# Edge loops of layers 0 and 3 of a four-layer graph network: four buffers, one copy of the marks, indices staged in pairs

## The chip, the cores and the metric
The kernel runs on one core of a Trainium2 chip, in one launch. The metric is the device time of the launch in microseconds, as the median of several runs.

## The reference
A graph network of four layers on 6250 nodes with 64 features and 206250 edges, sorted by their destination `dst`. Every layer adds its result to x after a layer norm and a relu. In the reference's calls `row` is src and `col` is dst. Cut to what the change touches:

```python
# layer 0: cosine weights, summed over edges of one row
Wh = h @ W + b
sim = dot(Wh[row], Wh[col]) / max(|Wh[row]| * |Wh[col]|, EPS)
base = adj_v * softplus(...) * (row != col)
prop_pos = segment_sum((base * relu(sim))[:, None] * Wh[col], row)
prop_neg = segment_sum((base * -relu(-sim))[:, None] * Wh[col], row)
out0 = scale * (coeff[0] * prop_pos + coeff[1] * prop_neg + coeff[2] * Wh)
# layer 3: a message of each edge, summed over edges of one row
edge_input = concatenate([x[row], x[col], edge_attr, edge_weight / 5])
h = silu(edge_input @ ew1 + eb1)
m_ij = silu(h @ ew2 + eb2)
agg = segment_sum(m_ij, row)
out3 = x + (silu(concatenate([x, agg]) @ nw1 + nb1) @ nw2 + nb2)
```
Layer 1 is a segment mean and a perceptron, layer 2 an edge perceptron with batch norms and a segment maximum.

## The kernel before
The edges are first sorted by their source on the chip, so that the edges of one `row` stand together. They are padded to 404 units of 512 edges (`UNITS`, `UE` = 4 tiles of 128). Layer 0 and layer 2 work on 202 double units (`HU`): one half of the partitions carries a unit of the first half of the edges, the other one of the second half. Layer 3 has 128 hidden features, so it takes one unit at a time, 404 of them.

Rows of the source side are not gathered: a table (`src_rows`, `src_wide`) has a node's row at the first of its edges and zeros elsewhere, and a scan over the edges (`a = mark * a + row`) carries it on. A second scan with the same marks (`seg = mark * seg + msg`) makes the segment sums. The marks (`same_as_before`, `same16` in bf16) say of each edge whether it has the source of the edge before it, and are spread over the partitions by a DMA. Rows of the destination side are gathered by POOL (GpSimd): an indirect DMA for 128 edges, with the indices in `idx`. All three edge loops (layer 0, L946 and after; layer 2's first pass, L1455 and after; layer 3, L1885 and after) issue 1616 of these.

Nothing schedules this kernel: each engine has its own instruction stream, written out by hand with semaphores between them. What each does for unit g in layer 0:
- SP loads `vr` (source rows, L989), marks `fm` for the first scan and `sm` for the second (both L997, `spread_marks`). In a turn of SP's loop the order is vr(g), fm(g), sm(g−1), each behind a wait for the user of the buffer two units before.
- POOL gathers `q` (L1025), eight DMAs, when the indices of g are staged, PE has turned unit g−2 and ACT has kept that unit's norms.
- PE transposes q (`qt`, L1040) and vr (`vt`, L1042), then the sums (`out`, L1069) of g−3, the weights (L1061) of g−2 and the dot products (L1053) of g−1.
- ACT copies indices (L1099) and couplings (L1104) twice a unit, norms (L1114, L1115), qt to b (L1109), squares a (L1111), takes roots (L1119) and gives out `ob` (L1125).
- DVE does the scan `a` (L1187), prod (L1193), the weights in six small steps and one wide one (L1200 to L1208), msg (L1214) and the scan `seg` (L1218).

In layer 3 SP loads `rec` (L1935), `vr` (L1937), `fm` and `sm` (L1928, 256 KB each); POOL gathers q (L1967, four DMAs); PE turns q and vr (L1990), then rec (`ft`, L1980), and has two matmuls (L1996, L2001) and the output's transposes (L2007); ACT stages indices (L2040), copies features (L2044), does two silus (L2048, L2053) and gives out; DVE does the scan a (L2108), part and total (L2111, L2114) and the scan seg (L2120). Every buffer of these loops has two copies (`Turn`, slot g mod 2).

Layer 2's second pass is written with `Quad`, `quad`, `quads` and `half_marks` (L903 to L943): four buffers, slot g mod 4, and marks that come as two DMAs of 64 partitions each (L944). In the first two loops the marks of both halves come in one DMA, whose source is

```python
def spread_marks(table, g):
    return table[0:EP, :].rearrange("(h e) o -> h (e o)", h=2)[:, bass.ds(g * UE, UE)].unsqueeze(1)\
        .to_broadcast([2, 64, UE])
```

Of the kernel before, what the change touches and what calls it, by code (L numbers as in the profile page):

```python
# [5 lines left out]
ALU = mybir.AluOpType  # L6
# [392 lines left out]
def sort_and_aggregate(c, KF, KB, start):  # L399
# [5 lines left out]
             "rec_out0", "rec_out1", "sort_step", "rows_read", "hi_read", "pads_in", "pads_zero",  # L405
             "rows_zero", "sync_waited", "pool_waited")
    S = {n: c.sem(n) for n in names}
    tables_out = [c.sem(f"table_out{t}") for t in range(TABLES)]
    start_at_one(c, [sem for name, sem in S.items() if not name.startswith("rec_out")])
# [538 lines left out]
def layer0_edges(c, coupling, mixes):  # L948
# [3 lines left out]
    names = ("pool_waited", "sync_waited", "staged",  # L952
             "t_up", "filled", "prodded", "squared", "sums_up", "rooted", "weights_made", "weights_up",
             "weighted", "seg_made", "out_up", "out_copied", "gathered0", "gathered1", "rows_in0", "rows_in1",
             "fm_in0", "fm_in1", "sm_in0", "sm_in1", "stored0", "stored1", "step", "b_kept", "norms_kept",
             "coupled")
    S = {n: c.sem("l0_" + n) for n in names}
    start_at_one(c, [sem for name, sem in S.items() if not name.startswith("gathered")])
    LOOPS = (HU - 4) // 2
    with ExitStack() as local:  # L960
# [3 lines left out]
        def two(name, shape, dt=F32):  # L964
            return [sb(f"{name}{s}", shape, dt) for s in range(2)]

        idx = two("idx", [P, T, 2], I32)
        cpl, rt, norm = two("cpl", [P, T, 2]), two("rt", [P, T * 2]), two("norm", [P, T, 2])
        q = two("q", [P, T, 2 * (D + 1)])
        vr, wide, ob = two("vr", [P, T, 2, D]), two("wide", [P, T, 2, D]), two("ob", [P, UE])  # L970
        fm, sm, a, a2, b, prod, seg = (two(n, [P, UE]) for n in ("fm", "sm", "a", "a2", "b", "prod", "seg"))
        den, rcp, sim, pos, mix, wgt = (sb(n, [P, T * 2]) for n in ("den", "rcp", "sim", "pos", "mix", "wgt"))
# [10 lines left out]
        @block.sync  # L983
        def _(sp):
            def rows_and_marks(g):
                if used(g.q):
                    sp.wait_ge(S["t_up"], g.n + 1)
                    waited(sp, S["sync_waited"])
                sp.dma_start(vr[g.s][:, :, :, :].rearrange("p k h d -> p (k h d)"), group_rows(c.src_rows, g.n))\  # L989
                    .then_inc(S[f"rows_in{g.s}"], 16)  # L990
                if used(g.q):
                    sp.wait_ge(S["filled"], g.n + 1)
                    waited(sp, S["sync_waited"])
                marks(fm, g, "fm_in")

            def marks(buf, g, sem):
                sp.dma_start(buf[g.s][:, :], spread_marks(c.same, g.n)).then_inc(S[f"{sem}{g.s}"], 16)  # L997

            def body(g):
                rows_and_marks(g)  # L1000
                if used((g - 1).q):
                    sp.wait_ge(S["seg_made"], g.n)
                    waited(sp, S["sync_waited"])
                marks(sm, g - 1, "sm_in")

            zero = Turn(0, 0)
            rows_and_marks(zero)
            body(zero + 1)
            body(zero + 2)
            turns(sp, body, 3, LOOPS - 1, HU)  # L1010
            sp.wait_ge(S["seg_made"], HU + 1)
            marks(sm, Turn(HU // 2 - 1, 1), "sm_in")

        @block.gpsimd
        def _(pool):
            with pool.Fori(0, HU // 2) as i:
                for s in range(2):
                    g = 2 * i + s
# [3 lines left out]
                    waited(pool, S["pool_waited"])  # L1022
                    for h in range(2):
                        for k in range(T):
                            nc.gpsimd.indirect_dma_start(  # L1025
                                q[s][:, k, h * (D + 1):(h + 1) * (D + 1)], None, c.normed_rows[h],
                                bass.IndirectOffsetOnAxis(idx[s][:, k, h:h + 1], 0)).then_inc(S[f"gathered{s}"], 16)

        @block.tensor
        def _(pe):  # L1030
            t = nc.tensor
            pe.sem_inc(S["t_up"], 1)

            def turn(g):
                pe.wait_ge(S[f"gathered{g.s}"], 128 * (g.q + 1))
                pe.wait_ge(S[f"rows_in{g.s}"], 16 * (g.q + 1) + 1)
                if used(g.q):
                    pe.wait_ge(S["prodded"], g.n)
                for k in range(T):
                    t.transpose(by_tile(qt[g.s][:, :])[:, k, :], q[g.s][:, k, 1:1 + 2 * D], c.ident[:, :])  # L1040
                for k in range(T):
                    mm = t.transpose(by_tile(vt[g.s][:, :])[:, k, :],  # L1042
                                     vr[g.s][:, k, :, :].rearrange("p h d -> p (h d)"), c.ident[:, :])
                mm.then_inc(S["t_up"], 1)

            def sums(g):

                pe.wait_ge(S["squared"], g.n + 2)
                pe.wait_ge(S["prodded"], g.n + 2)
                for n, rows in enumerate((a2, prod)):  # L1050
                    for k in range(T):
                        at = (n * T + k) * 2
                        mm = t.matmul(sums_ps[g.s][:, at:at + 2], by_tile(rows[g.s][:, :])[:, k, :], halves[:, :],  # L1053
                                      start=True, stop=True)
                mm.then_inc(S["sums_up"], 1)

            def weights(g):
                pe.wait_ge(S["weights_made"], g.n + 2)
                pe.wait_ge(S["weighted"], g.n + 1)
                for k in range(T):  # L1060
                    mm = t.transpose(by_tile(wt[:, :])[:, k, :],  # L1061
                                     wide[g.s][:, k, :, :].rearrange("p h d -> p (h d)"), c.ident[:, :])
                mm.then_inc(S["weights_up"], 1)

            def out(g):
                pe.wait_ge(S["seg_made"], g.n + 3)
                pe.wait_ge(S["out_copied"], g.n + 1)
                for k in range(T):
                    mm = t.transpose(ot[:, k * P:(k + 1) * P], by_tile(seg[g.s][:, :])[:, k, :], c.ident[:, :])  # L1069
                mm.then_inc(S["out_up"], 1)  # L1070

            zero = Turn(0, 0)
            for g in range(2):
                turn(zero + g)
                sums(zero + g)
            turn(zero + 2)
            weights(zero)

            def body(g, more=True):
                if more:  # L1080
                    turn(g + 2)
# [3 lines left out]

            turns(pe, body, 1, LOOPS, HU - 2)
            last = Turn(HU // 2 - 1, 0)
            body(last, more=False)
            weights(last + 1)
            out(last)  # L1090
            out(last + 1)

        @block.scalar
        def _(act):
            a_ = nc.scalar

            def stage(g):
                for h in range(2):
                    last = a_.copy(idx[g.s][:, :, h], c.dsti[:, bass.ds((g.n + h * HU) * T, T)])  # L1099
                last.then_inc(S["staged"], 1)  # L1100

            def couple(g):
# [1181 lines left out]
```

## Time and profile before

| | |
|---|---|
| median of 3 runs | 14576.63 us (14572.01 to 14595.28) |
| profiled execution | 14554.86 us, span 14553.1 us, mean granted clock 0.79 |
| layer 0's edge loop | 6030 to 8620 us |
| layer 2's first pass | 9075 to 11165 us |
| layer 3's edge loop | 11946 to 14340 us |
| busy over the span | PE 7399.2, DVE 6585.7, ACT 2587.6, POOL 9211.9 us |

The profile gives busy times per engine, groups of instructions by line with what ended the idle time before them, waits, and rows in order of time. Times are microseconds from the span's start; lines are those of the kernel above. SPq is the queue of SP, in which the issue of a DMA is an instruction with a duration of its own. PEclk is the granted TensorE clock as a share of full speed. The stretches of the table are read from the first and the last instructions of each loop; the sorting of the edges and the node parts of the layers fill the rest.

### The profile page before, as it was taken

To read this page: it belongs to the slowest core of one execution; us is meant where nothing else is said; L and a number is where in the kernel's file an instruction comes from. 1 tells how busy PE (TensorE), PEld (TensorE's weight loads), DVE (VectorE), ACT (ScalarE), POOL (GpSimd) and SP (SyncE) were. 2 spreads that over 40 slices of the span, in tenths; PEclk is the share of its full clock that TensorE was granted. 3 is DMA by queue.
4 is the path that set the end of the run, shared out by engine and by line. 5 is a ranking of instruction groups with operands and counts; after the bars stand their busy time and mean duration, and the time that the engine had idled before them with its cause. 6 is when DMAs were issued, how large, how long until landed. Compare 5 with 4: busy or idle time off the path is not lost. (4 is left out here: it accounts for less than half of the span.)

```text
span 14553.1 us, 176766 instructions
## 1 busy us (share of the span) xinstructions
PE 7399.2 (51%) x36526; PEld 5937.6 (41%) x36526; DVE 6585.7 (45%) x18929; ACT 2587.6 (18%) x8234; POOL 9211.9 (63%) x8457
## 2 busy tenths in 40 slices
PE   3555555555555554255555533111113737787775
PEld 2444444444444443255555532111112424444443
DVE  5744444444444443144444442222224826666663
ACT  0011111111111111011111110000001514444442
POOL 0388888888888884566666651777774036666663
PEclk9999999999999999555555555555556958888896
DMA  1133333333333333333333321444445817777773
GB/s 55 26 58 58 58 58 58 57 58 58 58 58 58 58 57 42 93 103 103 104 103 104 102 74 59 102 101 103 101 103 144 289 57 231 232 228 226 229 231 106
DMA packets 1612739, 1529.15 MB, mean 105 GB/s; under 512 B 917387, under 2 KB 1034336, under 8 KB 1610282
## 3 DMA queue, kind: packets, MB, share of 16 engines
q1 hardware_dynamic: 1016058, 966.68, 22.1%
q0 software_dynamic: 451200, 297.17, 15.6%
q10 hardware_dynamic: 145440, 264.83, 4.9%
q8 instruction: 16, 0.26, 0.0%
q14 instruction: 25, 0.20, 0.0%
HBM read 1001.01 MB, written 526.79 MB: 105 GB/s over the span
## 5 line engine op out<-in xcount | busy, mean ns | idle before, releaser
L654 POOL DMA_INDIRECT agg_part<-sums,row x1616 | 2534.7, 1568 | 1077.9 <-ACT rec L501 585.8
L1025 POOL DMA_INDIRECT l_q<-normed_rows,l_idx x1616 | 1601.2, 991 | 1040.6 <-issue 679.0
L1967 POOL DMA_INDIRECT l_q<-node_wide,l_idx x1616 | 1625.7, 1006 | 810.1 <-issue 532.3
L546 PE MATMUL picks<-hist_now,pick 104*128 104x64 f32 x3232 | 1090.9, 441 | 1996.2 <-ACT hist_now L506 1977.4
L1509 POOL DMA_INDIRECT l_q<-node_rows,l_idx x1616 | 1525.8, 944 | 572.6 <-issue 533.4
L657 POOL DMA_INDIRECT records<-rec,place x1616 | 1575.9, 975 | 492.2 <-issue 492.2
L546 PEld LDWEIGHTS picks<-hist_now,pick 104*128 104x128 f32 x3232 | 829.0, 317 | 2182.8 <-ACT hist_now L506 2163.7
L1523 PE MATMUL l_qt<-ident,l_q 128*128 128x128 f32 x808 | 224.4, 433 | 1765.3 <-DMA l_q<-node_rows,l_idx 1765.3
L613 DVE CUSTOM_DVE_ANT_0 junk<-picks,shot_lo 128x64 f32<-128x64 f32 x1616 | 266.0, 221 | 1566.2 <-PE picks L546 1566.2
L1569 DVE TENSOR_TENSOR_SCAN l_a<-l_fm,l_a,l_vt 128x512 f32<-128x512 f32 x202 | 258.4, 1279 | 1504.0 <-PE l_vt L1523 1504.0
L1040 PE MATMUL l_qt<-ident,l_q 128*128 128x128 f32 x808 | 224.5, 433 | 1343.3 <-DMA l_vr<-src_rows 1094.2
L1523 PEld LDWEIGHTS l_qt<-ident,l_q 128*128 128x128 f32 x808 | 144.5, 217 | 1845.0 <-issue 1845.0
L554 PE MATMUL total<-attr,same_dst 128*128 128x65 f32 x3232 | 787.4, 422 | 4.4 <-SPq L482 4.0
L554 PEld LDWEIGHTS total<-attr,same_dst 128*128 128x128 f32 x3232 | 737.2, 333 | 5.7 <-issue 5.0
L1214 DVE TENSOR_TENSOR l_msg<-l_b,l_pwt 128x512 f32<-128x512 f32 x202 | 138.8, 687 | 1251.7 <-PE l_pwt L1061 1251.7
L2108 DVE TENSOR_TENSOR_SCAN l_a<-l_fm,l_a,l_vt 128x512 f32<-128x512 f32 x404 | 513.7, 1272 | 411.4 <-PE l_vt L1990 407.0
L1040 PEld LDWEIGHTS l_qt<-ident,l_q 128*128 128x128 f32 x808 | 144.6, 217 | 1360.0 <-issue 1126.9
L2120 DVE TENSOR_TENSOR_SCAN l_seg<-l_sm,l_seg,l_msg 128x512 f32<-128x512 f32 x404 | 519.1, 1285 | 328.3 <-ACT l_msg L2053 325.4
L599 DVE SCALAR_TENSOR_TENSOR junk<-src_row,kf,below 128x128 f32<-128x128 f32 x1616 | 557.7, 345 | 0.0
L501 ACT COPY rec<-kf 128x12 f32<-128x12 f32 x404 | 81.1, 201 | 2678.2 <-DMA records<-rec,place 2678.1
L582 DVE TENSOR_TENSOR shot_hi<-kb,count_hi 128x416 bf16<-128x416 bf16 x404 | 239.1, 592 | 693.5 <-ACT kf L496 693.5
L506 ACT COPY hist_now<-hist 104x64 f32<-104x64 f32 x1616 | 343.7, 213 | 1059.7 <-PE hist L548 1059.7
(349 smaller groups left out, 18383.5 us busy)
## 6 DMA issues: line engine op xcount, KB each, us to landing
l_fm<-same_as_before SPq DMA_DIRECT2D x808, 256.0 KB
l_sm<-same_as_before SPq DMA_DIRECT2D x606, 256.0 KB
src_wide<-row_zeros SPq DMA_DIRECT2D x404, 256.0 KB
l_vr<-src_rows SPq DMA_DIRECT2D x404, 256.0 KB, 15.7
l_vr<-src_wide SPq DMA_DIRECT2D x404, 256.0 KB
seg_wide<-l_ob ACTq DMA_DIRECT2D x404, 256.0 KB
src_rows<-row_zeros SPq DMA_DIRECT2D x404, 128.0 KB
seg_rows<-l_ob ACTq DMA_DIRECT2D x202, 256.0 KB, 5.7
```

What stands on the lines that cost most here:

```text
L546: t.matmul(picks[:, k * LO:(k + 1) * LO], pick[s][:, k * P:(k + 1) * P], table[k % 2][:, :], start=True, stop=True).then_inc(S["picked"], 1)
L554: mm = t.matmul(total[:, k * (D + 1):(k + 1) * (D + 1)], same[:, k, :], attr[s][:, k, :], start=True, stop=True)
L599: last = v.scalar_tensor_tensor(junk_rank[:, k, :], src_row[:, k * P:(k + 1) * P], kf[s][:, k, 0:1], c.below[:, :], ALU.is_equal, ALU.mult ...
L654: nc.gpsimd.indirect_dma_start(c.agg_parts[n], bass.IndirectOffsetOnAxis(row[s][:, k:k + 1], 0), sums[s][:, k, :], None, compute_op=ALU.ad ...
L657: nc.gpsimd.indirect_dma_start(c.records, bass.IndirectOffsetOnAxis(place[s][:, k:k + 1], 0), rec[s][:, k, :], None).then_inc(S[f"rec_out{ ...
L1025: nc.gpsimd.indirect_dma_start(q[s][:, k, h * (D + 1):(h + 1) * (D + 1)], None, c.normed_rows[h], bass.IndirectOffsetOnAxis(idx[s][:, k, h ...
L1040: t.transpose(by_tile(qt[g.s][:, :])[:, k, :], q[g.s][:, k, 1:1 + 2 * D], c.ident[:, :])
L1509: nc.gpsimd.indirect_dma_start(q[s][:, k, h, :], None, c.node_rows, bass.IndirectOffsetOnAxis(idx[s][:, k, h:h + 1], 0)).then_inc(S[f"gath ...
L1523: mm = nc.tensor.transpose(by_tile(up[s][:, :])[:, k, :], rows[s][:, k, :, :].rearrange("p h d -> p (h d)"), c.ident[:, :])
L1967: nc.gpsimd.indirect_dma_start(q[s][:, k, :], None, c.node_wide, bass.IndirectOffsetOnAxis(idx[s][:, k:k + 1], 0)).then_inc(S[f"gathered{s ...
L2108: v.tensor_tensor_scan(a[g.s][:, :], fm[g.s][:, :], vt[g.s][:, :], a[1 - g.s][:, UE - 1:UE], ALU.mult, ALU.add).then_inc(S["filled"], 1)
L2120: v.tensor_tensor_scan(seg[g.s][:, :], sm[g.s][:, :], msg[g.s][:, :], seg[1 - g.s][:, UE - 1:UE], ALU.mult, ALU.add).then_inc(S["seg_made" ...
```

## The change
Layers 0 and 3 get their edge loops in the manner of layer 2's second pass:
- four buffers of `q`, `vr`, `rec` (layer 3) and marks, where there were two; PSUM and the results of the engines keep two (`g.s2`);
- one copy of the marks (`marks`), read by both scans, for `fm` and `sm`: in layer 0 as two DMAs of 64 partitions (f32), in layer 3 as one of 128 partitions in bf16 from `same16`;
- indices staged for two units by one ACT copy, once the gathers of both units before have landed (`restage`);
- layer 0: the couplings and the norms are no longer copied by ACT; DVE reads them where they are, and POOL waits for the weights of unit g−4 in place of the turn and the norms of g−2;
- layer 3: PE turns vr ahead of its wait for the gather, and q after it;
- semaphores that start at zero, and the first and last turns written out (`g.late`). `soft_sem` is another name of `sem` here; the loops of sorting and layer 2's first pass only use it for some of their semaphores.

The core of the diff:

```diff
@@ layer0_edges
-        idx = two("idx", [P, T, 2], I32)
-        q = two("q", [P, T, 2 * (D + 1)])
+        idx = many(2, "idx", [P, 2, 2 * T], I32)
+        q = many(4, "q", [P, T, 2 * (D + 1)])
+        vr = many(4, "vr", [P, T, 2 * D])
+        marks = many(4, "marks", [P, UE])
...
+            def body(g):
+                if g.late(4):
+                    sp.wait_ge(S["t_up"], g.n - 3)
+                sp.dma_start(vr[g.s][:, :, :].rearrange("p k d -> p (k d)"), group_rows(c.src_rows, g.n))\
                     .then_inc(S[f"rows_in{g.s}"], 16)
...
+                if g.late(4):
+                    sp.wait_ge(S["seg_made"], g.n - 3)
+                half_marks(sp, marks[g.s], c.same, g, S[f"marks_in{g.s}"])
...
-                    pool.wait_ge(S["staged"], g + 2)
-                    pool.wait_ge(S["t_up"], g + 1)
-                    pool.wait_ge(S["norms_kept"], g + 1)
+            def body(g):
+                pool.wait_ge(S["staged"], g.q2 + 1)
+                if g.late(4):
+                    pool.wait_ge(S["weights_made"], g.n - 3)
...
+            def restage(g):
+
+                if g.s2:
+                    act.wait_ge(S[f"gathered{g.s - 1}"], 128 * (g.q + 1))
+                    act.wait_ge(S[f"gathered{g.s}"], 128 * (g.q + 1))
+                    stage(g.q2 + 2, g.s // 2)
...
-                st.run(v.tensor_tensor(den[:, :], rt[g.s][:, :], norm[g.s][:, :, :].rearrange("p k h -> p (k h)"), ALU.mult))
+                st.run(v.tensor_tensor(den[:, :].rearrange("p (k h) -> p k h", h=2),
+                                       rt[g.s2][:, :].rearrange("p (k h) -> p k h", h=2),
+                                       q[g.s][:, :, 0:2 * (D + 1):2 * D + 1], ALU.mult))
...
@@ layer3_edges
+        marks = many(4, "marks", [P, UE], BF16)
...
+                sp.dma_start(rec[g.s][:, :, :], unit_rows(c.records, g)).then_inc(S[f"feat_in{g.s}"], 16)
+                sp.dma_start(vr[g.s][:, :, :], unit_rows(c.src_wide, g)).then_inc(S[f"rows_in{g.s}"], 16)
+                if g.late(4):
+                    sp.wait_ge(S["seg_made"], g.n - 3)
+                waited(sp, S["sync_waited"])
+                sp.dma_start(marks[g.s][:, :], c.same16[bass.ds(g.n * UE, UE), :].rearrange("e o -> (e o)")
+                             .partition_broadcast(P)).then_inc(S[f"marks_in{g.s}"], 16)
...
             def turn(g):
+                pe.wait_ge(S[f"rows_in{g.s}"], 16 * (g.q + 1))
+                if g.late(2):
+                    pe.wait_ge(S["part_made"], g.n - 1)
+                for k in range(T):
+                    t.transpose(by_tile(vt[g.s2][:, :])[:, k, :], vr[g.s][:, k, :], c.ident[:, :])
                 pe.wait_ge(S[f"gathered{g.s}"], 64 * (g.q + 1))
-                pe.wait_ge(S[f"rows_in{g.s}"], 16 * (g.q + 1) + 1)
...
+                for k in range(T):
+                    mm = t.transpose(by_tile(qt[g.s2][:, :])[:, k, :], q[g.s][:, k, :], c.ident[:, :])
                 mm.then_inc(S["t_up"], 1)
```

The order on SP's queue in the loop of layer 0, before (names begin with `l0_`; a row without a name is a wait; `[waits ...]` gives its semaphore):

```order
L989 ISA [waits l0_t_up]
L989 DMA l0_vr1<-src_rows 128x512
L997 ISA [waits l0_filled]
L997 DMA l0_fm1<-same_as_before 128x1x512
L997 ISA [waits l0_seg_made]
L997 DMA l0_sm0<-same_as_before 128x1x512
L987 ISA
```

The same place with the change:

```order
L990 ISA [waits l0_t_up]
L990 DMA l0_vr0<-src_rows 128x512
L945 ISA [waits l0_seg_made]
L945 DMA l0_marks0<-same_as_before 64x512
L945 ISA
L945 DMA l0_marks0<-same_as_before 64x512
L989 REGISTER_ALU
```
The two spreads over 128 partitions with three waits have become two over 64 partitions with two waits; vr comes first in both.

PE in the loop of layer 3, before:

```order
L1980 MATMUL l_pft<-ident,l_rec 17x128 x4
L1994 REGISTER_ALU
L1996 MATMUL l_ppre<-l_feat,l3n_w_attr 128x512
L2001 MATMUL l_pmy<-l_hid,l3n_w_hid 128x512
L2004 REGISTER_ALU
L2007 MATMUL l_pot<-ident,l_seg 128x128 x4
L1984 REGISTER_ALU
L1990 MATMUL l_qt<-ident,l_q 128x128 x4
L1990 MATMUL l_vt<-ident,l_vr 128x128 x4
```

PE in the loop of layer 3, with the change:

```order
L1955 MATMUL l_pft<-ident,l_rec 17x128 x4
L1970 REGISTER_ALU
L1973 MATMUL l_ppre<-l_feat,l3n_w_attr 128x512
L1979 MATMUL l_pmy<-l_hid,l3n_w_hid 128x512
L1986 MATMUL l_pot<-ident,l_seg 128x128 x4
L1961 REGISTER_ALU
L1963 MATMUL l_vt<-ident,l_vr 128x128 x4
L1964 REGISTER_ALU
L1966 MATMUL l_qt<-ident,l_q 128x128 x4
```
The same work in the same order, but the transposes of vr stand ahead of those of q.

## Rows read from the trace of the kernel before

**Rows 1.** Busy us (instructions) of PE, PEld, DVE, ACT, POOL; clock; DMA share; GB/s.
```profile
6030.00:8620.00 2590.00, 1445.95 (x6464) 1427.38 (x6464) 1142.81 (x2222) 510.11 (x2012) 1601.19 (x1616) 0.57 0.36 103
9075.00:11165.00 2090.00, 396.82 (x1616) 316.90 (x1616) 538.10 (x609) 60.90 (x400) 1525.79 (x1616) 0.50 0.42 101
11946.00:14340.00 2394.00, 1887.31 (x8080) 1110.60 (x8080) 1576.27 (x1618) 990.62 (x2021) 1625.73 (x1616) 0.88 0.77 228
```

**Rows 2.** Gathers by line: ns min/median/max, first and last start; the page's group of layer 2.
```profile
L1025 POOL DMA_INDIRECT l_q<-normed_rows,l_idx x1616: 938/945/1694, 6030.3 to 8584.1; - x180
...
L1509 POOL DMA_INDIRECT l_q<-node_rows,l_idx x1616: 938/945/973, 9075.0 to 11154.8; - x180
...
L1967 POOL DMA_INDIRECT l_q<-node_wide,l_idx x1616: 938/945/1927, 11947.7 to 14323.6; - x180
...
L1509 POOL DMA_INDIRECT l_q<-node_rows,l_idx x1616 | 1525.8, 944 | 572.6 <-issue 533.4
```

**Rows 3.** Waits 6100 to 8600 us, layer 0: us in total, times, longest.
```profile
PE l_qt L1040 <- DMA l_vr<-src_rows: 1094.2, 195, 6.3
...
POOL l_q L1025 <- PE l_vt L1042: 266.4, 97, 3.3
```

**Rows 4.** Timeline of SP's queue, layer 0: start us, us, queue, line, DMA.
```profile
7006.95 2.83 SPq L997 DMA_DIRECT2D l_sm<-same_as_before  x1
7010.17 3.82 SPq L989 DMA_DIRECT2D l_vr<-src_rows  x1
7014.24 2.65 SPq L997 DMA_DIRECT2D l_fm<-same_as_before  x1
7019.43 3.75 SPq L997 DMA_DIRECT2D l_sm<-same_as_before  x1
```

**Rows 5.** Timeline of SP's queue, layer 2's first pass.
```profile
10001.68 0.33 SPq L1493 DMA_DIRECT2D l_vr<-src_rows  x1
...
10012.95 0.53 SPq L1497 DMA_DIRECT2D l_fm<-same_as_before  x1
```

**Rows 6.** DMA view, 7000 to 7100 us: GB/s in 40 slices of 2.5 us.
```profile
GB/s 73 139 165 73 72 73 135 164 73 73 73 107 185 73 72 72 81 221 72 73 73 61 230 88 73 71 59 215 102 73 73 62 173 120 74 71 72 178 141 73
```

**Rows 7.** Landing of layer 0's vr (L989); issue (ns) and landing of half marks (L944).
```profile
DMA to landing us min/median/max: 6.6/15.7/18.5
...
L944 SPq DMA_DIRECT2D l2b_marks<-breaks x404: 465/485/615, 11183.7 to 11608.7; - x135
...
DMA to landing us min/median/max: 2.5/3.6/4.6
```

**Rows 8.** Waits 12000 to 14300 us, layer 3: us in total, times, longest.
```profile
PE l_qt L1990 <- DMA l_q<-node_wide,l_idx: 440.4, 228, 4.0
...
POOL l_q L1967 <- ACT l_idx L2040: 173.6, 112, 3.0
```

**Rows 9.** Two stretches of layer 3, columns as in rows 1.
```profile
13000.00:13010.00 10.00, 7.17 (x24) 3.74 (x23) 4.08 (x5) 2.91 (x6) 7.87 (x8) 0.70 0.78 231
...
13020.00:13030.00 10.00, 8.02 (x40) 4.88 (x40) 7.27 (x8) 4.15 (x10) 7.13 (x8) 1.00 0.83 250
```

**Rows 10.** Timeline of layer 3: two turns of PE that follow each other.
```profile
13003.23 0.66 PE L1990 MATMUL l_qt<-ident,l_q 128*128 128x128 f32 x4 [2.83 <-DMA l_q<-node_wide,l_idx]
...
13010.07 0.94 PE L1990 MATMUL l_qt<-ident,l_q 128*128 128x128 f32 x4
```

**Rows 11.** Timeline of one unit of layer 0.
```profile
7000.88 1.11 PE L1040 MATMUL l_qt<-ident,l_q 128*128 128x128 f32 x4 [5.55 <-DMA l_vr<-src_rows]
...
7005.42 1.28 DVE L1218 TENSOR_TENSOR_SCAN l_seg<-l_sm,l_seg,l_msg 128x512 f32<-128x512 f32 x1
...
7006.05 2.01 PE L1053 MATMUL l_sums<-l_halves,l_prod 128*128 128x2 f32 x8
7006.16 1.30 POOL L1025 DMA_INDIRECT l_q<-normed_rows,l_idx  x1 [0.30 <-issue]
...
7009.79 0.69 DVE L1208 TENSOR_TENSOR l_wide<-l_mix,l_cpl 128x512 f32<-128x512 f32 x1
```

**Rows 12.** DVE's second scan in layer 3, 12000 to 14300 us: busy us, mean ns.
```profile
L2120 DVE TENSOR_TENSOR_SCAN l_seg<-l_sm,l_seg,l_msg 128x512 f32<-128x512 f32 x391 | 502.4, 1285 | 319.2 <-ACT l_msg L2053 316.5 <-issue 1.0
```

More of the change, by code:

```diff
@@ L1029, in _ @@
+            for n in range(4):
+                body(quad(n))
+            quads(pool, body, 4, HU)
         @block.tensor
@@ L1084, in body @@
                 sums(g + 1)
[L1086 to L1091, printed above, removed]
+            quads(pe, body, 1, HU - 2)
+            out(quad(HU - 3))
+            weights(quad(HU - 2))
+            sums(quad(HU - 1))
+            out(quad(HU - 2))
+            weights(quad(HU - 1))
+            out(quad(HU - 1))
         @block.scalar
@@ L1095, in _ @@
             a_ = nc.scalar
[L1097 to L1102, printed above, removed]
-                for h in range(2):
-                    last = a_.copy(cpl[g.s][:, :, h], coupling[:, bass.ds((g.n + h * HU) * T, T)])
-                last.then_inc(S["coupled"], 1)
-            def squares(g):
-                act.wait_ge(S["t_up"], g.n + 3)
-                a_.copy(b[g.s][:, :], qt[g.s][:, :]).then_inc(S["b_kept"], 1)
-                act.wait_ge(S["filled"], g.n + 3)
-                a_.activation(a2[g.s][:, :], a[g.s][:, :], ACT.Square).then_inc(S["squared"], 1)
@@ L1136, in _ @@
-            for g in range(2):
-                act.wait_ge(S[f"gathered{g}"], 128)
-                norms(zero + g)
-                stage(zero + 2 + g)
-                squares(zero + g)
-                roots(zero + g)
-            act.wait_ge(S["gathered0"], 256)
-            stage(zero + 4)
-            act.wait_ge(S["weights_made"], 2)
-            norms(zero + 2)
-            def body(g, feed=True, more=True):
-                act.wait_ge(S["weighted"], g.n + 1)
+                act.wait_ge(S["out_up"], g.n + 1)
@@ L1159, in body @@
                 give(g - 1)
                 roots(g + 1)
[L1162 to L1167 removed]
+            quads(act, body, 1, HU - 5)
+            for n in range(HU - 5, HU - 1):
+                body(quad(n), more=n + 2 < HU - 4)
+            give(quad(HU - 2))
+            give(quad(HU - 1))
@@ L1971, in _ @@
+            for n in range(4):
+                body(quad(n))
+            quads(pool, body, 4, UNITS)
         @block.tensor
@@ L2035, in _ @@
+            body(quad(UNITS - 1), ahead=0)
+            out(quad(UNITS - 1))
         @block.scalar
@@ L2063, in _ @@
-            zero = Turn(0, 0)
-            stage(zero)
-            stage(zero + 1)
-            first(zero)
-            first(zero + 1)
-            for g in range(2):
-                act.wait_ge(S[f"gathered{g}"], 64)
-                stage(zero + 2 + g)
-            hidden(zero)
-            def body(g, ahead=(1, 2, 4), back=True):
-                if 2 in ahead:
+                act.wait_ge(S["out_up"], g.n + 1)
+                if g.late(2):
+                    act.wait_ge(S[f"stored{g.s2}"], 16 * g.q2)
@@ new lines, in give, with body @@
+                a_.copy(ob[g.s2][:, :], ot[:, :]).then_inc(S["out_copied"], 1)
+                act.wait_ge(S["out_copied"], g.n + 1)
+                act.dma_start(c.seg_wide[bass.ds(g.n * UE, UE), :].rearrange("(p k) d -> p (k d)", k=T),
+                              ob[g.s2][:, :]).then_inc(S[f"stored{g.s2}"], 16)
+            stage(0, 0)
+            stage(1, 1)
+            first(quad(0))
+            first(quad(1))
+            restage(quad(1))
+            hidden(quad(0))
+            def body(g, ahead=2, feed=True):
+                if ahead > 1:
@@ L2204, in gnn @@
         c.nc = nc
-        c.sem = lambda name: whole.enter_context(nc.semaphore(name))
+        c.sem = c.soft_sem = lambda name: whole.enter_context(nc.semaphore(name))
         (c.x, c.src, c.dst, c.edge_attr_16, c.edge_attr_64, c.edge_weight, c.edge_weight_n2) = ins[:7]
```

529 lines of the change are left out of this document (243 added, 286 removed).

## The prediction
> **What bounds the kernel now.** I read first the busy times by stage. Each of the three edge loops issues 1616 gathers on POOL [rows 1], and POOL is the busiest engine in layer 0 (1601 of 2590 us) and in layer 2's first pass (1526 of 2090); in layer 3 PE is busier (1887 against 1626 us of 2394), but at a mean clock of 0.88. The second view is the same gathers by their source lines [rows 2]: a median of 945 ns everywhere, but from first to last start 2553.8 us in layer 0, 2079.8 us in layer 2, 2375.9 us in layer 3. Layer 2's pass, in which POOL waits for hardly anything but its own issue (533 of 573 us idle [rows 2]), shows what 1616 gathers cost at the least: 1.29 us each. The other two are 474 and 296 us above it. That is all the change can win, apart from the gathers' own stretch: their busy times add 75 us (1601.2 − 1525.8) and 100 us (1625.7 − 1525.8) [rows 1].
>
> What ends the waits in layer 0: PE before its transposes waits 1094 us for the source rows l_vr, 195 times, while POOL is at its own issue pace but for some 270 us [rows 3]. The SP queue shows why l_vr is late [rows 4]: the issues of l_sm, l_vr and l_fm follow each other with hardly a pause and take 2.8, 3.8, 2.7 and 3.8 us, where in layer 2, which spreads one copy of marks a unit, the same kinds take 0.33 and 0.53 us [rows 5]. So a queue is full. The DMA view of 100 us has long plateaus at 72 or 73 GB/s [rows 6]. If the gathers' part of them is their 32 KB per 1.25 us = 26 GB/s, some 47 GB/s are left for a spread of marks: 262 KB take 5.6 us, two of them 11.2 us, and l_vr's 262 KB about 1.2 us more: 12.4 us, against a unit's 2553.8 / 202 = 12.64 us. Layer 0 is bound by two trickling spreads a unit. l_vr, queued behind them, lands 15.7 us after its issue [rows 7].
>
> In layer 3, POOL waits 174 us in 112 places for ACT's copy of the indices and PE 440 us in 228 for the gathered rows [rows 8]: a loop of two buffers where each is the other's cause, over the landing time. At full clock it runs faster: 8 gathers in 10 us with PE 8.02 us busy [rows 9]. The unit that begins after a wait of 2.83 us, where the mean clock of the 10 us is 0.70 [rows 9], has its next turn 6.84 us later [rows 10].
>
> **Layer 0's change.** *Marks*: two spreads over 128 partitions become two halves of 64 partitions, each with a plain source. The nearest row is layer 2's second pass: 64 KB halves (bf16) issue in 485 ns and land in 3.6 us [rows 7]. Here they are 128 KB in f32. Bounds: they land as those do (two free DMAs), or trickle as the whole does (5.6 us a unit, one copy instead of two). Even the second end is under POOL's 10.3 us a unit, with l_vr 6.8 us; I take the first, the nearer in form, but at this step both give the same loop. The Trainium skill ("DMA: Bandwidth & Descriptors", section "Why a DMA increments its semaphore by 16 and not by 1") says that a transfer uses as many engines, up to 16, as divide the slowest dimensions of both sides: 2 for the source that is [2, 64, 512], 16 for 64 partitions. The trace's plateau agrees; by it the trickle is gone, which is the first of the two ends. *SP's order*: vr(n) waits for the turn of n−4, marks(n) for the segment scan of n−4, and vr(n+1) is queued behind that; the scan is over three units before it is needed: nothing. SP issues 3 DMAs a unit, as before. *POOL*: gather(n) waits for weights(n−4) instead of the turn and norms of n−2: two units more of lead, so the 2.66 us holes [rows 3] go. *ACT*: 12 small copies a unit less, one more in two units; ACT is busy 510 of 2590 us: nothing. *DVE* reads norms and coupling itself, same size and count: nothing; all the same buffers in SBUF. What is late next: PE's part of a unit at the low clock is from 7000.88 to 7008.06 = 7.2 us, and DVE's weighing ends after 7010.48, when the next turn doesn't wait for it [rows 11]; both are under 10.3. So POOL is next, with 2079.8 us plus stretch.
>
> *Stretch*: a gather that runs beside DVE's scan of l_seg takes 1.30 us instead of 0.94 [rows 11]. Today's sum, 75 us, with gathers in a larger share of a shorter loop, (2553.8 / 2160) × 75 = 89; some scans fall into the issue gaps: I take 80. Bounds 0 and 200 (202 scans at the most that a gather has been lengthened, 1927 − 945 = 982 ns [rows 2]). Layer 0: 2553.8 − 2159.8 = **−394 us**.
>
> **Layer 3's change.** The marks go from 2 × 256 KB to 128 KB a unit, SP's issues from 4 to 3 (333 ns each, hidden). Four buffers let POOL run 4 units (20 us) ahead of PE, and PE's slow stretches of 6.8 us are caught up at the pace of rows 9. The index copy in pairs takes one ACT copy of two units when both have landed, with 8 gathers (10 us) staged ahead; before, 4 gathers (5 us). PE's turn takes l_vt ahead of the wait for the gather: 0.6 us earlier after it, off the path of POOL: nothing. POOL's pace is 2079.8 us plus stretch; PE needs 8.02 of 10 us at full clock there [rows 9], so it fits by 2 us in 10, with the clock up. Stretch: today 100 us or 0.25 us a scan (404 scans), bounds 0 and 404 × 0.98 = 396; as more scans meet a running gather, I take 0.37, near today's: 150. Layer 3: 2375.9 − 2229.8 = **−146 us**.
>
> Other edits (semaphores from zero, soft_sem, which is the same function as sem here; prologues): nothing, a few us once.
>
> **Sum**: −394 − 146 = −540. Against the profiled execution 14554.9 this is 14015; that execution is 22 us (0.15%) below the median of 14576.6, which becomes **14037 us**.
>
> **Rivals.**
> *A: no stretch, or less POOL waiting than in layer 2.* 770 us go: 13807. For: the marks in layer 3 are half as wide. Against: the second operand of the scan remains. With today's stretches (75 + 100) it is 13982, and with the 39 us each that POOL still waits in layer 2 for its indices and PE (572.6 − 533.4) saved in both loops, 13904.
> *B: layer 3 falls short.* Either each of the 404 scans stretches a gather by its 0.98 us (396 instead of 150: 14283), or PE's clock keeps falling and the unit stays at 5.88 us (0 instead of 146: 14183). For: 10 us with PE 8.02 busy leave PE little to catch up with; mean clock 0.88. Against: at clock 1.00 POOL already keeps 8 in 10 us.
> *C: layer 0 stays.* If a half spread takes the 5.6 us of a whole one, two halves cost what two copies do: only layer 3 gains, 14431. The change then doesn't do for layer 0 what it says. Against: rows 7.
> *D: POOL stops for the whole of each DVE operation with two operands in SBUF.* Per unit of layer 3 one scan (1285 ns [rows 12]), of layer 0 one scan and l_wide (1.28 + 0.69 us [rows 11]): 404 × 1.285 + 202 × 1.97 = 917 us on the floor of 2 × 2079.8: 147 us slower than today, 14724. It decides from a mean stop of 770 / 606 = 1.27 us a scan. Against: the longest gather ever is 0.98 us above the median [rows 2], the one in rows 11 by 0.36. The Trainium skill ("SBUF — State Buffer", section "Who interferes with whom") has a DVE instruction with two SBUF inputs contend with a GpSimd one that reads SBUF, over a port pair that it calls an exclusive lock; taken literally that gives this rival's time. The trace agrees that the contention exists and that the gathers of layer 2, whose scan reads PSUM, never pass 973 ns; it shows no stop as long as the operation.
> *E: staging in pairs.* If POOL waits at every pair for landing, copy and restart, at the longest such wait of today, 3.0 us [rows 8]: 303 pairs × 3.0 = 909 against 770: +139, 14716. It decides from 2.54 us a pair. Against: the second slot holds the next pair, 10 or 20 us of gathers, and ACT is not busy.
>
> **How the numbers follow.** Forecast (both loops at POOL's pace with a stretch like today's) 0.57; A 0.07; B 0.22; C 0.06; D 0.02 and E 0.02; combinations that cancel, within 0.2% (29 us; about what a measurement of this kernel can tell from no change), 0.04. Faster: 0.57 + 0.07 + 0.22 + 0.06 = 0.92, same 0.04, slower 0.04. The range goes from 13850 (A's mixed cases of 13904, with 50 us of the stretch gone) to 14320 (B's 14283, and the 22 us between execution and median): left out are the end of A, C, D, E and the cancelling cases, under 0.2.
>
> **What would show it.** Right: in layer 0 the SP issues of l_vr at 0.33 us, landing under 6 us, no plateaus at 73 GB/s; PE waits for l_q, not l_vr; first to last gather 2140 to 2180 us in layer 0 and 2180 to 2280 in layer 3; POOL's idle nearly all "issue"; PE's clock in layer 3 over 0.9. Wrong: marks in DVE's waits, or l_vr still first in PE's, speak for C; gathers with a mean over 1.1 us in layer 3 for B or D; POOL waiting for l_idx every second unit for E; POOL waiting for PE's turn in layer 3 with a clock under 0.9 for B.

## The result and the profile after

The changed kernel takes 13921.7 us (median of 4 runs, 13898.0 to 13927.8) against 14584.2 us of the kernel before (median of 4): ratio 0.9543, 95% interval 0.9526 to 0.9559, 662 us less. The forecast was 14037 us, the range 13850 to 14320. The profiled execution took 13927.8 us with a span of 13926.0.

The busy times by stage, same columns as [rows 1] (layer 0, layer 2's first pass, and layer 3 from its first to its last gather):

```profile
6026.00:8192.00 2166.00, 1443.76 (x6464) 1424.18 (x6464) 1132.23 (x2222) 395.54 (x907) 1644.23 (x1621) 0.59 0.39 98
8645.00:10730.00 2085.00, 396.82 (x1616) 316.91 (x1616) 537.56 (x607) 60.89 (x400) 1518.02 (x1609) 0.50 0.42 101
...
11509.60:13693.80 2184.20, 1856.52 (x8049) 1082.68 (x8049) 1570.62 (x1608) 955.13 (x1808) 1692.00 (x1616) 0.89 0.64 177
```

The gathers by source line, and under each what ended POOL's idle time before them (us, times), as in [rows 2]:

```profile
L1009 POOL DMA_INDIRECT l_q<-normed_rows,l_idx x1616: 940/944/1919, 6026.0 to 8156.8; - x180
...
  issue: 492.2, 1615
  ACT l_idx L1086: 83.3, 1
...
L1491 POOL DMA_INDIRECT l_q<-node_rows,l_idx x1616: 938/944/975, 8636.4 to 10720.5; - x180
...
L1937 POOL DMA_INDIRECT l_q<-node_wide,l_idx x1616: 940/944/1937, 11509.6 to 13693.8; - x180
...
  issue: 462.6, 1518
  ACT l_idx L2016: 70.6, 48
  PE l_qt L1966: 15.2, 50
```

From first to last start layer 0's gathers take 2130.8 us (2553.8 before), layer 3's 2184.2 (2375.9): 423 and 192 us less, 615 of the 627 us between the two profiled executions. In both loops POOL no longer waits for anything once it has begun: 492.2 us over the 1615 gaps between gathers is 0.305 us a gap, the issue of a gather, and no gap is over 0.32 us. The wait of 83.3 us in layer 0 lies ahead of the first gather. So do 56 us of layer 3's 548.4 us of idle time; its other waits for ACT and PE are gaps of 0.30 us as well. The page's groups show where the rest of the time is:

```profile
L1937 POOL DMA_INDIRECT l_q<-node_wide,l_idx x1616 | 1692.9, 1048 | 548.4 <-issue 462.6
L1009 POOL DMA_INDIRECT l_q<-normed_rows,l_idx x1616 | 1639.6, 1015 | 575.5 <-issue 492.2
L1491 POOL DMA_INDIRECT l_q<-node_rows,l_idx x1616 | 1524.7, 943 | 578.2 <-issue 534.4
```

Gathers of 0.944 us that nothing holds up, with gaps of 0.305 us, take 2016 us from first to last start (1524.7 + 492.2, less the last gather's own 0.9). Both changed loops are that plus a stretch of their gathers, 115 and 168 us. Layer 2's pass, the yardstick of the forecast, takes 2084 us though its gathers are not stretched: its POOL pauses. The timeline of POOL there:

```profile
8776.25 0.94 POOL L1491 DMA_INDIRECT l_q<-node_rows,l_idx  x1 [0.30 <-issue]
8782.44 0.94 POOL L1491 DMA_INDIRECT l_q<-node_rows,l_idx  x1 [5.25 <-issue]
8783.69 0.94 POOL L1491 DMA_INDIRECT l_q<-node_rows,l_idx  x1 [0.30 <-issue]
```
Such a pause stands behind the first gather after every 112, 14 times in a pass. Counted in the trace of the kernel before, they are in all three loops at the same places (2.2 to 2.6 us in layer 0, 2.1 to 5.6 in layer 2, 2.2 to 4.5 in layer 3); in the changed kernel only in layer 2.

In layer 0 the queue of SP is free. Its waits, and PE's, from 6100 to 8150 us; then SP's timeline, the DMA view and l_vr's landing (us, min/median/max), which answer to [rows 3, 4, 6, 7]:

```profile
PE l_qt L1028 <- DMA l_q<-normed_rows,l_idx: 663.4, 194, 4.1
...
SPq L945 <- DVE l_seg L1203: 1663.3, 194, 9.3
...
7006.85 1.14 SPq L945 DMA_DIRECT2D l_marks<-same_as_before  x2
7008.26 0.35 SPq L990 DMA_DIRECT2D l_vr<-src_rows  x1
...
GB/s 54 27 132 131 133 27 129 61 191 27 108 64 208 41 34 113 216 45 27 132 140 124 27 132 120 140 24 130 119 138 27 132 106 157 27 98 66 213 42 28
...
DMA to landing us min/median/max: 2.6/3.3/5.3
```
The plateau at 73 GB/s has become one at 27: the gathers alone, as the 26 GB/s of the prediction's split. PE waits for gathered rows, SP for the scan that frees the marks.

### The profile page after: what moved, and what is told of

It is laid out like the page before. It is cut to its first block and busy times, and to the rows that moved or that the text cites. A ratio compares the mean times of both kernels' runs of the same rounds, so it can differ in the third digit from the quotient of the medians.

```text
span 13926.0 us, 170361 instructions
## 1 busy us (share of the span) xinstructions
PE 7375.2 (53%) x36526; PEld 5910.1 (42%) x36526; DVE 6578.9 (47%) x18929; ACT 2442.2 (18%) x6921; POOL 9315.3 (67%) x8457
## 5 line engine op out<-in xcount | busy, mean ns | idle before, releaser
L1937 POOL DMA_INDIRECT l_q<-node_wide,l_idx x1616 | 1692.9, 1048 | 548.4 <-issue 462.6
L1009 POOL DMA_INDIRECT l_q<-normed_rows,l_idx x1616 | 1639.6, 1015 | 575.5 <-issue 492.2
L1491 POOL DMA_INDIRECT l_q<-node_rows,l_idx x1616 | 1524.7, 943 | 578.2 <-issue 534.4
L1551 DVE TENSOR_TENSOR_SCAN l_a<-l_fm,l_a,l_vt 128x512 f32<-128x512 f32 x202 | 258.5, 1280 | 1508.2 <-PE l_vt L1505 1508.2
L2107 DVE TENSOR_TENSOR_SCAN l_seg<-l_marks,l_seg,l_msg 128x512 f32<-128x512 bf16 x404 | 519.5, 1286 | 279.6 <-ACT l_msg L2041 256.6
L2089 DVE TENSOR_TENSOR_SCAN l_a<-l_marks,l_a,l_vt 128x512 f32<-128x512 bf16 x404 | 514.8, 1274 | 275.8 <-PE l_qt L1966 261.6
L1979 PE MATMUL l_pmy<-l_hid,l3n_w_hid 128*128 128x512 f32 x808 | 535.0, 749 | 0.4 <-ACT l_hid L2035 0.4
```

Source lines behind the costliest of these rows:

```text
L1009: nc.gpsimd.indirect_dma_start(q[g.s][:, k, h * (D + 1):(h + 1) * (D + 1)], None, c.normed_rows[h], bass.IndirectOffsetOnAxis(idx[g.s // 2 ...
L1491: nc.gpsimd.indirect_dma_start(q[s][:, k, h, :], None, c.node_rows, bass.IndirectOffsetOnAxis(idx[s][:, k, h:h + 1], 0)).then_inc(S[f"gath ...
L1937: nc.gpsimd.indirect_dma_start(q[g.s][:, k, :], None, c.node_wide, bass.IndirectOffsetOnAxis(idx[g.s // 2][:, g.s2 * T + k:g.s2 * T + k + ...
L1979: t.matmul(my[:, :], w2, hid[g.s2][:, :], start=True, stop=True).then_inc(S["msg_up"], 1)
L2089: v.tensor_tensor_scan(a[g.s2][:, :], marks[g.s][:, :], vt[g.s2][:, :], a[1 - g.s2][:, UE - 1:UE], ALU.mult, ALU.add).then_inc(S["filled"], 1)
L2107: v.tensor_tensor_scan(seg[g.s2][:, :], marks[g.s][:, :], msg[g.s2][:, :], seg[1 - g.s2][:, UE - 1:UE], ALU.mult, ALU.add).then_inc(S["seg ...
```

## The experiments

Loops are compared by the time from first to last gather in their profiles; a loop whose code is the same in several kernels gives its variation (layer 3's of the changed kernel 2165 to 2190 us in seven of them; layer 3's of the kernel before 2375.9 us there and 2394.6 in e1_halves).

### e1_halves: the kernel before, layer 0's marks as halves

```diff
-                sp.dma_start(buf[g.s][:, :], spread_marks(c.same, g.n)).then_inc(S[f"{sem}{g.s}"], 16)
+                half_marks(sp, buf[g.s], c.same, g, S[f"{sem}{g.s}"])
```


> The kernel before, with both spreads of marks in layer 0 (fm and sm) as two DMAs of 64 partitions each, nothing else. Theory (layer 0 was bound by the two trickling spreads): its gathers need about 2200 us from first to last start instead of 2554, SP's issue of l_vr falls to 0.33 us and it lands in under 6 us; time about 14584 - 350 = 14230 us. Rival (the two buffers bound it): the loop stays above 2450 us, time above 14480. Beside that: the pauses of POOL after every 112th gather (14 in a loop, in all three loops before; 2.3 us in layer 0) stay if two buffers make them, and go if the spreads did.

14154.8 us, ratio 0.970 (0.9684 to 0.9716). The landing of l_vr and the gathers of layer 0:

```profile
L989 SPq DMA_DIRECT2D l_vr<-src_rows x202: 333/346/586, 6034.9 to 8171.1; - x101
...
DMA to landing us min/median/max: 2.6/3.7/4.6
...
L1025 POOL DMA_INDIRECT l_q<-normed_rows,l_idx x1616: 938/944/1932, 6036.3 to 8181.7; - x180
```
The loop is 2145.4 us: 408 of the 423 us of layer 0 come from the form of the marks' DMAs alone, the same bytes as halves, with two buffers, two copies of the marks and ACT's twelve copies as before. (A half has a plain source and reaches 64 partitions, and there are two for each spread; which of these counts was not taken apart.) The 14 pauses stayed (3.0 to 3.9 us), so the spreads do not make them. What the rest of the change adds in layer 0 is 15 us: the pauses go, which is 42 us, and the stretch grows by 27 (from 87 to 114).

### e2_spread: the changed kernel, layer 0's marks as one spread

```diff
-                half_marks(sp, marks[g.s], c.same, g, S[f"marks_in{g.s}"])
+                sp.dma_start(marks[g.s][:, :], spread_marks(c.same, g.n)).then_inc(S[f"marks_in{g.s}"], 16)
```


> The changed kernel with layer 0's marks as one spread over 128 partitions from the [2, 64, 512] source instead of two halves. Theory (one trickling spread of about 5.6 us a unit stays under POOL's 10.5 us): no change, layer 0 at 2131 us, total within 30 us of 13922. Rival (the form of the spread is what counts, its trickle holds l_vr back): layer 0's loop at 2300 us or more, total above 14090. If POOL's pauses after every 112th gather come from the trickle, 14 of them return (2 to 5 us each, 30 to 70 us); if from the number of buffers, none.

13947.8 us, 26 more than the changed kernel, the loop 2150.8: as the theory said. l_vr lands late again, but not too late:

```profile
L990 SPq DMA_DIRECT2D l_vr<-src_rows x202: 331/336/6337, 6038.5 to 8167.6; - x101
...
DMA to landing us min/median/max: 7.7/8.4/16.9
```
One trickling spread a unit fits under POOL's 10.5 us, two did not. No pause came back. The 20 us of the loop are the gathers' busy time (1659 against 1640 us).

### e3_two: two buffers of gathered rows in layer 3

```diff
-                if g.late(4):
-                    pool.wait_ge(S["t_up"], g.n - 3)
+                if g.late(2):
+                    pool.wait_ge(S["t_up"], g.n - 1)
```
with `q` of two buffers, `q[g.s2]`.

> The changed kernel with two buffers of gathered rows in layer 3 (POOL waits for the turn of the unit two before), four of everything else. Theory (the depth of the gather buffers is what layer 3 gained by): POOL waits again for PE and for the index copy, the clock falls again, loop 2184 -> about 2370 us, total about 14110. Rival (the bytes of the marks, 512 KB -> 128 KB a unit, were it): loop stays within 30 us of 2184, total 13922 to 13950. Pauses after every 112th gather: back if two buffers make them (14 of 2 to 5 us).

14003.9 us, the loop 2251.3: 67 us more, about a third of the 186 that the theory said, and more than the rival's 30. POOL's waits from 11600 to 13700 us, against [rows 8]:

```profile
POOL l_q L1938 <- issue: 465.4, 1430, 2.0
POOL l_q L1938 <- PE l_qt L1967: 83.0, 75, 2.7
POOL l_q L1938 <- ACT l_idx L2017: 0.6, 2, 0.3
```
The depth of q is worth 67 us here: POOL's gaps grow by 97 us in all, most of it waits for PE, and the gathers are stretched by 30 us less. The 174 us that POOL waited for ACT's index copy before are gone here too, with two buffers: that part of layer 3's gain goes with the staging in pairs (10 us of gathers ahead instead of 5) and whatever else differs from the kernel before. No pause after the 112s.

### g4_bf16 and g2_f32: the bytes of layer 3's marks

g4_bf16 is the kernel before with `fm` and `sm` in bf16, g2_f32 the changed one with `marks` in f32:

```diff
-                sp.dma_start(buf[g.s][:, :], c.same[bass.ds(g.n * UE, UE), :].rearrange("e o -> (e o)")
+                sp.dma_start(buf[g.s][:, :], c.same16[bass.ds(g.n * UE, UE), :].rearrange("e o -> (e o)")
```


> The kernel before with both copies of layer 3's marks in bf16 (2 x 128 KB instead of 2 x 256 KB a unit), two buffers as they are. Theory (layer 3 was bound by two buffers of gathers over the landing time, not by bytes): loop 2376 -> 2350 to 2376 us, total within 30 us of 14576. Rival (bytes: the faster landing shortens the waits that two buffers leave): loop 2300 us or less, total 14500 or less.

> The changed kernel with layer 3's single copy of marks in f32 (256 KB a unit instead of 128 KB). Theory (layer 3 is bound by POOL's gathers alone, the DMAs have room): loop 2184 us as before within the 13 us by which it varies between kernels, total 13922 within 20. Rival (the bytes count: DMA share 0.63 in the changed kernel, 0.77 in the one before): loop 2200 us or more.

g4_bf16: 14544.4 us against 14596.7 of the kernel before beside it, ratio 0.9969 (0.9956 to 0.9982), 26 to 64 us less. Its loop, 2358.8 us in one execution, is what the theory said, and 17 us below that of the kernel before; two executions of the old layer 3 differ by 19, so the loop alone does not tell this from nothing. The total says that the bytes are worth something, less than the rival's; where it lies is not shown. g2_f32: 13917.2 us, the loop 2158.9, 25 us shorter and not longer; nothing lost. Once POOL bounds the loop, the bytes cost nothing.

### g3_order: PE's turn of layer 3 in the old order

```diff
-                    t.transpose(by_tile(vt[g.s2][:, :])[:, k, :], vr[g.s][:, k, :], c.ident[:, :])
                 pe.wait_ge(S[f"gathered{g.s}"], 64 * (g.q + 1))
...
+                    mm = t.transpose(by_tile(vt[g.s2][:, :])[:, k, :], vr[g.s][:, k, :], c.ident[:, :])
```


> The changed kernel with PE's turn of layer 3 in the old order: wait for the gather, transposes of q, then those of vr. Theory (off POOL's path, as in the prediction: nothing): loop 2184 us within 15, total 13922 within 20. Rival (PE's gaps grow by the transposes that no longer fill them, the clock falls more often): mean clock in layer 3 under 0.86 and loop over 2200 us.

Neither: 13884.3 us (13873 to 13896), 37 us faster than the changed kernel, and the loop 2146.0, 38 us shorter and outside the 2165 to 2190 of its siblings. The view by stage:

```profile
11529.00:13675.00 2146.00, 1809.56 (x8036) 1085.43 (x8037) 1555.46 (x1607) 962.77 (x1807) 1653.85 (x1615) 0.89 0.66 180
```
The clock is the same 0.89; what fell is POOL's busy time, 1692 to 1654 us. The order of PE moves DVE's second scans against the gathers: counted in the traces, they hold up as many (338 against 331), but each by 0.38 us in the mean where it was 0.50 (the next section has the mechanism). vr ahead of the wait costs 38 us here, 20 to 44 against the seven loops with the new order.

### f4_psum: what stretches the gathers

Built on e4_l2quad (below). Layer 3's messages stay in PSUM (and layer 0's, in `wt`, alike):

```diff
-                a_.activation(msg[g.s2][:, :], my[:, :], ACT.Silu, bias=b2).then_inc(S["msg_made"], 1)
+                a_.activation(my[:, :], my[:, :], ACT.Silu, bias=b2).then_inc(S["msg_made"], 1)
...
-                v.tensor_tensor_scan(seg[g.s2][:, :], marks[g.s][:, :], msg[g.s2][:, :], seg[1 - g.s2][:, UE - 1:UE],
+                v.tensor_tensor_scan(seg[g.s2][:, :], marks[g.s][:, :], my[:, :], seg[1 - g.s2][:, UE - 1:UE],
```


> The kernel e4_l2quad with the messages of layers 0 and 3 left in PSUM: DVE (layer 0) and ACT (layer 3) write them over their own input there, so that the second scan reads marks from SBUF and messages from PSUM, and PE's next write of that bank waits for the scan. Theory (gathers are stretched by the DVE operations with two operands in SBUF): layer 3's gathers fall from 1681 us busy to about 1530, its loop from 2172 to about 2025; layer 0's from 1646 to about 1560 (its wide operation still reads two), loop 2137 -> 2050. Total 13848 - 235 = 13615 us. Rival (PE, which now waits for the scan before its second matmul, becomes the bound in layer 3): gathers short as above, but POOL waits for PE or indices, loop above 2120 us; total 13700 to 13850. Rival (the stretch has another cause): busy times unchanged.

13591.2 us, ratio 0.9335 (0.9314 to 0.9355), 257 us below e4_l2quad (229 by the two ratios, each to the kernel before beside it) and the fastest of all. The loops of layers 0 and 3 are 102 and 156 us shorter. Its gathers:

```profile
L1008 POOL DMA_INDIRECT l_q<-normed_rows,l_idx x1616: 940/944/1360, 6026.9 to 8062.1; - x180
...
L1931 POOL DMA_INDIRECT l_q<-node_wide,l_idx x1616: 940/944/976, 11344.9 to 13361.3; - x180
...
11345.00:13361.00 2016.00, 1727.26 (x8042) 1009.18 (x8043) 1570.30 (x1607) 948.60 (x1807) 1523.99 (x1615) 0.95 0.69 191
```
In layer 3 no gather is over 976 ns, and the loop is 2016 us, the floor. DVE does the same scans in the same time (1.28 us). In layer 0 the longest is 1360 ns: the wide operation still reads two operands from SBUF, and all 74 gathers that are over 980 ns there start inside one (19 us of stretch in all). PE now waits for the scan before it, and that held up nobody: POOL's idle time is issue alone in both loops.

The changed kernel's timeline shows how a scan holds a gather (layer 3, POOL and DVE):

```profile
13020.05 1.37 POOL L1937 DMA_INDIRECT l_q<-node_wide,l_idx  x1 [0.30 <-issue]
13024.22 1.76 POOL L1937 DMA_INDIRECT l_q<-node_wide,l_idx  x1 [0.30 <-issue]
13037.56 1.93 POOL L1937 DMA_INDIRECT l_q<-node_wide,l_idx  x1 [0.30 <-issue]
...
13019.38 1.28 DVE L2107 TENSOR_TENSOR_SCAN l_seg<-l_marks,l_seg,l_msg 128x512 f32<-128x512 bf16 x1 [0.60 <-ACT l_msg L2041]
13023.94 1.28 DVE L2107 TENSOR_TENSOR_SCAN l_seg<-l_marks,l_seg,l_msg 128x512 f32<-128x512 bf16 x1 [0.55 <-ACT l_msg L2041]
13037.45 1.28 DVE L2107 TENSOR_TENSOR_SCAN l_seg<-l_marks,l_seg,l_msg 128x512 f32<-128x512 bf16 x1 [0.29 <-ACT l_msg L2041]
```
The three scans end at 13020.66, 13025.22 and 13038.73, the three gathers at 13021.42, 13025.98 and 13039.49: each 0.76 us after its scan. All 324 gathers of this loop that take over 1 us do so (0.749 to 0.756 us, 5th to 95th percentile, counted over the trace): a gather that starts inside the scan waits for its end. The whole count of layer 3 has an edge on each side. The 37 gathers that start in the scan's first 0.1 us are not held (at most 947 ns); there the scan is the longer one, up to 1.35 us in place of 1.28. Those that start in its last 0.2 us are hardly held (at most 977 ns). The loop has its own control: the first scan, `l_a`, is as long but takes `l_vt` from PSUM, and none of the 405 gathers that start inside it is over 980 ns. In layer 0 the wide operation holds gathers in the same way, 196 of them, to 0.82 us after its end; it makes 41 of the 114 us there.

### e4_l2quad: layer 2's first pass in the same manner

Four buffers of rows and marks, half marks, indices in pairs, as in layer 0.

> The changed kernel with layer 2's first pass written in the same manner: four buffers of rows and marks, half marks, indices in pairs. Theory (layer 2's 14 pauses of 5 us and POOL's waits of 44 us come from two buffers): its gathers need 1525 + 492 = 2017 us from first to last start instead of 2084, total 13922 - 67 = 13855 us. Rival (the pauses belong to this pass's gathers of 256 B rows, or to something else that stays): loop 2084 to 2045 us, total 13880 or more.

13848.2 us, ratio 0.9492 (0.9477 to 0.9508), as the theory said; no pause, and all of the idle time after the first gather is issue (492.3 us in 1615 gaps):

```profile
L1491 POOL DMA_INDIRECT l_q<-node_rows,l_idx x1616: 940/944/972, 8650.4 to 10666.5; - x180
```

### f1_first, f3_four, f2_idx, g1_sems: which part takes the pauses away

Each varies layer 2's pass alone, and was executed once; what is read from them is the pauses, not the total. f1_first writes POOL's first two units out ahead of its loop, f3_four makes the loop's body four units, f2_idx takes e4_l2quad with indices staged a unit at a time, and g1_sems takes it with the gathers on two semaphores:

```diff
-    S.update({f"gathered{s}": c.soft_sem(f"l2_gathered{s}") for s in range(4)})
+    S.update({f"gathered{s}": c.soft_sem(f"l2_gathered{s}") for s in range(2)})
...
-                if g.late(4):
-                    pool.wait_ge(S["t_up"], g.n - 3)
+                if g.late(2):
+                    pool.wait_ge(S["t_up"], g.n - 1)
```


> The changed kernel; in layer 2's first pass alone, POOL's first pair of units is written out ahead of its loop, which then runs from 1 instead of 0 (two buffers, two gather semaphores, indices a unit at a time, as they are). Question: what makes POOL pause 14 times, after every 112th gather. If the form of the loop's start makes it, the pauses go and the 1616 gathers take 2015 to 2025 us from first to last start; if not, 2084 us with 14 pauses of about 5 us (rival: number of semaphores, staging, or loop length).

> The changed kernel; in layer 2's first pass alone, POOL's loop has bodies of four units instead of two, and the last two units are written out (two buffers, two gather semaphores, indices a unit at a time). If the length of the loop's body makes the pauses, they go or change their period from 112 gathers: about 2016 us. If neither this nor the start of the loop nor the staging does, the number of the gathers' semaphores is left: 14 pauses, 2084 us.

> The kernel e4_l2quad (four buffers and no pauses in layer 2's first pass, 2016 us) with that pass's indices staged a unit at a time by two copies into two buffers, as in the kernel before. If the pauses come from the staging (the gathers read indices that were rewritten while the unit before was in flight), 14 of them return: about 2084 us. Rival: 2016 us, no pause: the staging has no part in them, and pairs are worth nothing here.

> The kernel e4_l2quad; in layer 2's first pass the gathers count on two semaphores instead of four, and so that these are unambiguous POOL waits for PE's turn of the unit two before instead of four (e3_two had that wait with four semaphores, and no pauses). What is left as the cause of the pauses is the number of semaphores: then 14 pauses of about 5 us are back after every 112th gather, 2016 -> about 2085 us. If they are not back, the cause lies in something that none of the runs varied alone.

The totals, in this order: 13925.4, 13925.2, 13835.2 and 13884.7 us. Layer 2's loop: 2084.2 us with 14 pauses, 2088.0 with 14, 2016.0 with none, 2040.3 with 14. So neither the start nor the length of the loop, nor the staging, makes them; with two semaphores in place of four they are back, each after the same 112 gathers, but 2.0 to 2.1 us long instead of 5:

```profile
8784.50 0.94 POOL L1491 DMA_INDIRECT l_q<-node_rows,l_idx  x1 [0.30 <-issue]
8787.48 0.94 POOL L1491 DMA_INDIRECT l_q<-node_rows,l_idx  x1 [2.04 <-issue]
```
g1_sems also has POOL wait for the turn of two units before. e3_two has that wait with four semaphores and no pauses, in layer 3, so the wait by itself does not make them. Over all kernels here, the 17 loops whose gathers count on two semaphores have the 14 pauses each, and the 25 with four have none.

What happens inside the pause is open. Trickling spreads beside it do not by themselves make it long: in the kernel before the pauses of layer 0, with two such spreads a unit, are 2.2 to 2.6 us, and in e1_halves, with none there, 3.0 to 3.9. Its length goes with the time from the issue of the gather before it to the last packet of the gathers' queue (correlation 0.93 over the 238 pauses): 2.1 us in g1_sems, around 5 in layer 2's first pass of the changed kernel. That is as if POOL waited there until its gathers had landed; no run tests it.

## Why the prediction was right, and where its terms were off

- *What bounded layer 0: right, and shown.* e1_halves takes 408 us with the form of the DMA alone; e2_spread shows that one spread a unit would have done. The split of the plateau (26 GB/s of gathers, 47 for a spread) held: without spreads the plateau is 27, and in a pause of layer 2, where POOL issues nothing, the rate stays at 49 GB/s while a spread is in flight (kernel before, 9205 to 9225 us in slices of 0.5; the pause is from 9215.8 to 9221.3). From 9219.5 to 9220.5, the slices with 49 and 57 just before the 41, all packets are the spread's:
```profile
GB/s 344 148 49 107 62 78 78 53 102 57 102 49 49 90 4 205 279 107 74 250 287 66 33 94 94 53 49 49 49 49 57 41 0 0 0 78 98 344 115 262
```
- *POOL as the next bound of both loops: right.* Its idle time is issue alone. The forecast of 2159.8 us for layer 0 came out at 2130.8, below the 2140 to 2180 that the prediction named as its sign, that of 2229.8 for layer 3 at 2184.2.
- *The floor was the mis-sized term.* "Layer 2's pass ... shows what 1616 gathers cost at the least": 2079.8 us, but the least is 2016. POOL's 14 pauses, 67 us or 63 beyond ordinary gaps, stood in that floor as issue. They had to be counted apart (the 533 us of issue are 0.35 us a gather, where a gap in the timeline is 0.30). The prediction's rival A took off only the 39 us of waits. That is 64 us in each loop, of which the stretches, 35 us larger than forecast in layer 0 (115) and 18 in layer 3 (168), gave back part: 29 and 46 us remain. That the total came so near is in part luck: the floor was too high by 128 us in the two loops, the stretch too low by 53.
- *Two buffers also meant two semaphores.* The change took the pauses out of two loops by adding semaphores for its buffers, which the prediction priced at nothing. Beyond an ordinary gap they were 29 us in layer 0, 42 in layer 3.
- *Layer 3.* The sum of the 192 us is 259 us less of gaps on POOL and 67 us more of stretch. Of the gaps, the waits for the index copy (174 us between 12000 and 14300) go even with two buffers of q, and the pauses are 42. By single runs, the depth of q is worth 67 us (e3_two), the bytes something (26 to 64 us of the total by g4_bf16, 17 of the loop), and the new order on PE costs 38, which the prediction had as nothing. The parts overlap, and the staging in pairs was not taken alone. The prediction's "PE's clock in layer 3 over 0.9" did not come: 0.89, and the loop was at POOL's pace all the same.
- *Rival D.* Its mechanism is there: the second scan blocks POOL to its end. What was wrong is the price of the whole operation for each scan. A gather is held only if it starts inside the scan, and then for what is left of it less 0.2 us, so 404 scans of 1.285 us cost 168 us, 0.42 us each. The prediction's "it shows no stop as long as the operation" drew the wrong conclusion from a longest stretch of 0.98 us: the gather's end follows the scan's by 0.75 us every time. [rows 11] have it once already: the scan ends at 7006.70 and the gather at 7007.46. The exclusive lock that the Trainium skill describes ("SBUF — State Buffer", section "Who interferes with whom") is what the runs show, by the 0.75 us above. Which of the two is held goes by which was there first: the 37 gathers that start in the scan's first 0.1 us are not.
- *The rest.* Of the 115 us between 14037 and 13922, 75 are these two loops and 12 lie in small shifts between the stages; the other 28 come from the step from an execution to the median, up by 22 us before and down by 6 after, which is within the spread of single runs (30 us).

## What to carry to other kernels

Before a stage is taken as the floor of another, look at its gaps one by one: a regular pause hides in a mean. A broadcast DMA is cheap or ruinous by its form: as halves the marks of a unit cost nothing, as spreads from the two-level source two of them a unit filled the queue and held back what was behind them, and one still fitted (e2_spread). Where POOL's gathers are the bound, keep one operand of every long DVE operation in PSUM: here 257 us, with no wait on POOL in return.

## What was not expected of the hardware

- With two semaphores counting the gathers POOL pauses once in every 112, 14 times in 1616, for 2 to 6 us (17 loops); with four it does in none of 25 loops.
- A gather that starts during a DVE scan with two SBUF operands, 0.1 us after its start or later, ends 0.75 us after the scan (324 of 324 in layer 3's loop, 5th to 95th percentile 0.749 to 0.756); with one operand in PSUM none is over 0.976 us.
- An order on PE that only fills a wait can move POOL's time (38 us), through the phase of DVE's scans (0.38 against 0.50 us for each gather held).
